# Causal mask moved from two TensorE additions to a GpSimd select behind the exponential, with a third buffer for probabilities and for query/key parts

## The chip, the cores and the metric

One core of one Trainium2 chip runs the whole program. The metric is the device time of one execution in microseconds; for the kernel before the change three executions gave 4331.35, 4341.38 and 4343.31, with a median of 4341.38 us.

## The reference

Eight sequences of 1024 tokens, 256 channels, 16 heads of 16 channels pass through two attentions and a mixture of experts, all in float32:

```
# first attention (numerator from rotated, denominator from unrotated queries and keys)
attn_num = exp(q_rot @ k_rot.T / 4);  attn_den = sum(exp(q @ k.T / 4), over all keys)
attn = where(causal == 0, 0, attn_num / attn_den);  y = attn @ v;  out = y @ w_out.T + b_out
...
# second attention: latent keys and values, softmax over the causal scores only
scores = where(causal, q @ k.T / 4, -inf);  attn = softmax(scores);  out = (attn @ v) @ Wo.T
...
# experts: the argmax of four gate logits picks one MLP of 1024 hidden channels per token
```

The layer input is added back after both attentions; each is preceded by a normalization.

## The kernel before

**Stages.** `build_sequences` does both attentions for the eight sequences; `build_experts` then sorts tokens by expert and runs the MLPs. The change lies in the first. Its work is one list of items, made by `attention`, `project_first`, `project_second`, `finish` and `maxima`; every engine walks the same list in the same order and does its own share of each item. While sequence q is in one attention, the projections of the next one are spread between the attention's items. The loop over `items_of_loop` is one period: first attention of one sequence (a = 0), then the second attention (a = 1) of the sequence before it.

**Steps.** Each attention has four groups of four heads, and each group twelve steps (`STEPS`): a half of 512 queries and a block of 128 keys. Eight of the twelve lie on the diagonal: their query ranges are 512, 384, 256 and 128 wide and begin at their key block. A step is

- `num`: TensorE writes key-by-query scores for four heads into PSUM (two slots for widths 512 and 384, one for 256 and 128; the ring has three slots for all users). On a diagonal step each head's score matmul (L769) is followed by a second matmul (L773), identity times a 128x128 table of 0 and -1e30, that adds the mask to the first 128 queries. ScalarE then takes the exponential into `prob` (L873).
- `pv`: TensorE multiplies `prob` with the values into `o_bank` (L813), one step behind its `num`; `prob` has two buffers. After the last step of a half, `o_bank` is copied out and `ot` turns it (L826).
- a = 0 also has `den`: 16 score tiles per group, whose exponentials ScalarE sums (L781, L884). a = 1 also has `max`: TensorE makes query-by-key scores (L795) with a mask matmul of its own (L798), VectorE takes row maxima (L1125), `mx` and `maxrow` turn them and send them by DMA into three extra rows of the queries; the first `num` of the next group waits for that DMA.

**Projections.** A unit is 128 channels of queries or keys. `proj` makes it, `swap` and `sine` and `cosine` rotate it; GpSimd's share is one product with the cosine table (L915), which stands at `proj` in its queue. VectorE splits each unit, plain and rotated for a = 0, into three bfloat16 `parts` (`split`, L1018 to L1022); SP writes them to DRAM (`parts`, L552) and reads them back stacked per group (`group`, L505). `parts` has two buffers, so a split waits for the DMAs of the job two earlier. SP is one queue in list order: a `group` waits for all parts written so far and for `pv` of the group that used the buffer.

**Residual.** SP loads the layer input again (`residual`, L532), GpSimd adds the bias to all 2048 elements of a partition in one instruction (L904), and VectorE adds the output projection to it (`op`, L1090).

Of the kernel before, what the change touches and what calls it, by code (L numbers as in the profile page):

```python
# [13 lines left out]
P = 128  # L14
D = 256
# [16 lines left out]
SLOTS = 3  # L32

# [102 lines left out]
def attention(a, q, beside):  # L136
# [12 lines left out]
    for s in range(NALL):  # L149
# [24 lines left out]
    items += [("pv", a, NALL - 1, q), ("ot", a, GROUPS - 1, 1, q)]  # L174
# [77 lines left out]

class Plan:
# [4 lines left out]
    def __init__(self, items):  # L258
# [5 lines left out]
        self.slot = number(lambda x: x[0] in self.USE_SLOT)  # L264
        self.bank = number(lambda x: x[0] in ("ot", "mx"))
# [47 lines left out]
def build_sequences(nc, x, wqkv, wout, bout, norms, wq, wdkv, wuk, wuv, wo, lnp, gate, gate_b,  # L313
# [5 lines left out]
    with ExitStack() as ctx:  # L319
# [26 lines left out]
        mask_sb = sb("mask_sb", [P, 2, P], BF16)  # L346
# [14 lines left out]
        parts = sb("parts", [P, 2, PARTS, T], BF16)  # L361
# [6 lines left out]
        prob = sb("prob", [P, 2, GROUP * HALF])  # L368
# [7 lines left out]
        mrow = sb("mrow", [GROUP * TT, 2, P])  # L376
# [21 lines left out]
        parts_out = [sem(f"parts_out{i}") for i in range(2)]  # L398
        stack_in = [sem(f"stack_in{i}") for i in range(2)]
        pv_done = sem("pv_done")  # L400
        o_drained = sem("o_drained")
# [36 lines left out]
        def run(items, early):  # L438
# [55 lines left out]
            with nc.Block(no_gpsimd_drain=True) as block:  # L494

                @block.sync
                def _(sp):
# [11 lines left out]
                    out_count = [0, 0]  # L509
                    for item in items:  # L510
# [29 lines left out]
                        elif kind == "parts":  # L540
# [10 lines left out]
                            for t in range(PARTS):  # L551
                                sp.dma_start(scratch[row, 8 * blk:8 * blk + 8, t],  # L552
                                             parts[:, job % 2, t, :]).then_inc(parts_out[job % 2], 16)
                            out_count[job % 2] += 16 * PARTS
                        elif kind == "group":
                            if item == ("group", 0, 2, 0):
                                for dst, src in late_consts:
# [5 lines left out]
                                                     and k[2] % NSTEP == NSTEP - 2, item)  # L563
# [3 lines left out]
                            for i in range(2):  # L567
                                if out_count[i]:
                                    sp.wait_ge(parts_out[i], out_count[i])
# [33 lines left out]
                    for i in range(2):  # L603
                        if out_count[i]:
                            sp.wait_ge(parts_out[i], out_count[i])
                        if plan.stack_total[i]:
# [14 lines left out]
                def _(pe):  # L621
# [89 lines left out]
                    for item in items:  # L711
# [35 lines left out]
                        elif kind == "num":  # L747
# [4 lines left out]
                            diagonal = lo == kb * P  # L752
# [12 lines left out]
                            for k in range(heads):  # L765
# [18 lines left out]
                        elif kind == "max":  # L784
# [6 lines left out]
                            for k in range(2 if w <= HALF else 1):  # L791
                                lhs = head(turned, g % 2, 0, j + k, STACK)[:, qb * P:(qb + 1) * P]
                                for at in range(0, w, HALF):
# [5 lines left out]
                                                        mask_sb[:, 1, :], start=False, stop=True)  # L799
                            give(item, last)  # L800
                        elif kind == "pv":
# [10 lines left out]
                            for j in range(GROUP):  # L812
# [3 lines left out]
                                    prob[:, plan.pv[item] % 2, j * HALF:j * HALF + w],  # L816
# [21 lines left out]
                def _(act):  # L838
                    for item in items:
# [23 lines left out]
                        elif kind == "num":  # L863
# [8 lines left out]
                            dst = prob[:, n % 2, heads * part * HALF:heads * (part + 1) * HALF]  # L872
# [26 lines left out]
                def _(pool):  # L899
                    for item in items:  # L900
                        kind, q = item[0], item[-1]
                        if kind == "residual":
                            pool.wait_ge(residual_landed, 16 * (plan.residual[item] + 1))
                            nc.gpsimd.tensor_tensor(xs_of(q)[:, :, :], xs_of(q)[:, :, :], bout_sb[:].unsqueeze(1).to_broadcast([P, TT, D]),  # L904
                                                    ALU.add).then_inc(bias_added, 1)
                        elif kind == "proj":

                            n = plan.unit[item]
                            wait_drained(pool, item)
# [9 lines left out]
                def _(dve):  # L919
# [85 lines left out]
                    def split(item):  # L1005
# [4 lines left out]
                        par = job % 2  # L1010
# [15 lines left out]
                    for item in items:  # L1026
# [56 lines left out]
                        elif kind == "op":  # L1083
                            h = item[2]
                            if item[1] == 0 and h == 0:
                                dve.wait_ge(bias_added, plan.residual[("residual", q)] + 1)
# [41 lines left out]
                        elif kind == "mx":  # L1128
# [5 lines left out]
                            nc.vector.tensor_scalar(mrow[:, 0, :], t_bank[0:GROUP * TT, 0:P], -1.0, None,  # L1134
                                                    ALU.mult).then_inc(t_drained, 1)
                            dve.wait_ge(t_drained, plan.bank[item] + 1)
                            link(nc.vector.tensor_copy(mpart[:, 0, :], mrow[:, 0, :]))
                            link(nc.vector.tensor_tensor(mrow[:, 1, :], mrow[:, 0, :], mpart[:, 0, :], ALU.subtract))
                            link(nc.vector.tensor_copy(mpart[:, 1, :], mrow[:, 1, :]))
                            nc.vector.tensor_tensor(mpart[:, 2, :], mrow[:, 1, :], mpart[:, 1, :],  # L1140
# [421 lines left out]
```

## Time and profile before

| | |
|---|---|
| median of three executions | 4341.38 us |
| profiled execution | 4340.19 us |
| its span on the engines | 4338.4 us (1.8 us lie around it) |
| TensorE busy | 3648.8 us, 84% of the span |
| ScalarE, VectorE, GpSimd busy | 2435.6, 2135.0, 365.2 us |
| granted TensorE clock over the span | 0.937 |

The attentions end near 3740 us; sorting and experts fill the rest. From about 750 us on the attention stage repeats every 450 us or so. Matmuls overlap in the pipeline, so a matmul's duration holds its latency too; the distance from one start to the next is what it occupies.

### The profile page before, as it was taken

To read this page: it belongs to the slowest core of one execution; us is meant where nothing else is said; L and a number is where in the kernel's file an instruction comes from. 1 tells how busy PE (TensorE), PEld (TensorE's weight loads), DVE (VectorE), ACT (ScalarE), POOL (GpSimd) and SP (SyncE) were. 2 spreads that over 40 slices of the span, in tenths; PEclk is the share of its full clock that TensorE was granted. 3 is DMA by queue.
4 is the path that set the end of the run, shared out by engine and by line. 5 is a ranking of instruction groups with operands and counts; after the bars stand their busy time and mean duration, and the time that the engine had idled before them with its cause. 6 is when DMAs were issued, how large, how long until landed. Compare 5 with 4: busy or idle time off the path is not lost. (4 is left out here: it accounts for less than half of the span.)

```text
span 4338.4 us, 56901 instructions
## 1 busy us (share of the span) xinstructions
PE 3648.8 (84%) x21744; PEld 1812.5 (42%) x21744; DVE 2135.0 (49%) x3744; ACT 2435.6 (56%) x3791; POOL 365.2 (8%) x218
## 2 busy tenths in 40 slices
PE   3877888888888878887888888888888778599999
PEld 2223333333343334333433333333333333388888
DVE  4431567356644575357536653556255756432121
ACT  1888853885377636874587448754785233222322
POOL 1000000010000000000000000000000000023332
PEclk8999999999899989999999999999999888789999
DMA  5435322732253325432541244324532122221111
GB/s 115 97 80 101 70 53 58 142 60 59 51 124 69 71 60 108 79 71 60 105 88 44 58 104 93 69 50 87 114 71 53 23 52 50 90 66 53 53 56 40
DMA packets 185181, 319.75 MB, mean 74 GB/s; under 512 B 28142, under 2 KB 62191, under 8 KB 183792
## 3 DMA queue, kind: packets, MB, share of 16 engines
q1 hardware_dynamic: 175952, 289.35, 30.8%
q0 software_dynamic: 8960, 26.75, 2.0%
q8 instruction: 176, 2.88, 0.3%
q14 instruction: 93, 0.76, 0.1%
HBM read 214.43 MB, written 102.37 MB: 73 GB/s over the span
## 5 line engine op out<-in xcount | busy, mean ns | idle before, releaser
L873 ACT ACTIVATE prob<-slot 128x1024 f32<-128x1024 f32 (+2 forms) x1280 | 1190.2, 939 | 1184.5 <-PE slot L773 657.4
L884 ACT ACTIVATE slot<-slot 128x1024 f32<-128x1024 f32 x1024 | 1045.9, 1022 | 80.3 <-PE slot L781 80.1
L769 PE MATMUL slot<-turned 99*128 99x512 bf16 (+6 forms) x3072 | 829.4, 344 | 236.9 <-DVE maxes L1125 60.9
L1125 DVE TENSOR_REDUCE maxes<-slot 128x1 f32<-128x768 f32 (+7 forms) x768 | 707.9, 954 | 339.8 <-PE slot L798 336.5
L781 PE MATMUL slot<-plain 96*128 96x512 bf16 x2048 | 620.4, 394 | 126.2 <-ACT slot L884 69.6
L813 PE MATMUL o_bank<-prob,vs 128*17 128x512 f32 (+3 forms) x6144 | 687.1, 522 | 10.2 <-DVE o_sb L1147 5.3
L769 PEld LDWEIGHTS slot<-turned 96*128 96x128 bf16 (+1 forms) x3072 | 281.2, 101 | 691.2 <-issue 168.3
L795 PE MATMUL slot<-turned 96*128 96x512 bf16 (+3 forms) x1536 | 411.7, 347 | 151.5 <-DVE maxes L1125 79.2
L773 PE MATMUL slot<-mask_sb,idb 128*128 128x128 bf16 x2048 | 403.7, 225 | 0.0
L915 POOL TENSOR_TENSOR tmp<-tmp,table_sb 128x1024 f32<-128x1024 f32 x64 | 159.2, 2488 | 2438.5 <-ACT tmp L856 1378.8
L781 PEld LDWEIGHTS slot<-plain 96*128 96x128 bf16 x2048 | 149.0, 99 | 449.4 <-ACT slot L884 187.6
L795 PEld LDWEIGHTS slot<-turned 96*128 96x128 bf16 x1536 | 128.2, 102 | 442.3 <-DVE maxes L1125 146.9
L1391 PE MATMUL h_ps<-xgt,w_now 128*128 128x256 f32 x1120 | 249.1, 381 | 0.0
L1403 PE MATMUL y_ps<-w_sb,hst 128*128 x1120 | 247.3, 379 | 0.0
L798 PE MATMUL slot<-mask_sb,idb 128*128 128x128 bf16 x1024 | 232.0, 235 | 0.0
L1403 PEld LDWEIGHTS y_ps<-w_sb,hst 128*128 128x128 f32 x1120 | 212.8, 190 | 28.9
L1391 PEld LDWEIGHTS h_ps<-xgt,w_now 128*128 128x128 f32 x1120 | 211.4, 191 | 27.6
L773 PEld LDWEIGHTS slot<-mask_sb,idb 128*128 128x128 bf16 x2048 | 206.5, 101 | 27.2 <-issue 19.5
L1480 DVE TENSOR_TENSOR yo<-y_ps,yo 128x256 f32<-128x256 f32 x70 | 29.7, 425 | 381.2 <-PE y_ps L1403 381.2
L813 PEld LDWEIGHTS o_bank<-prob,vs 128*17 128x17 f32 x6144 | 104.6, 97 | 255.2 <-issue 213.8
L1428 ACT ACTIVATE xgt<-x_ps,norms_sb 128x256 f32<-128x256 f32 x70 | 29.4, 471 | 303.9 <-PE x_ps L1378 303.9
L884 ACT ACTIVATION_READ_ACCUMULATOR slot<-slot 128x1 f32 x1024 | 199.5, 195 | 0.0
(155 smaller groups left out, 3363.8 us busy)
## 6 DMA issues: line engine op xcount, KB each, us to landing
head_parts<-parts SPq DMA_DIRECT2D x288, 256.0 KB
turned<-head_parts SPq DMA_DIRECT2D x448, 128.0 KB, 8.3
plain<-head_parts SPq DMA_DIRECT2D x224, 128.0 KB, 7.0
turned<-head_parts SPq DMA_DIRECT2D x64, 384.0 KB, 6.1
turned<-head_parts SPq DMA_DIRECT2D x64, 256.0 KB, 6.6
plain<-head_parts SPq DMA_DIRECT2D x32, 384.0 KB, 4.5
xs<-in_x SPq DMA_DIRECT2D x9, 1024.0 KB, 17.8
plain<-head_parts SPq DMA_DIRECT2D x32, 256.0 KB, 5.3
```

The lines of the kernel that those rows point to most:

```text
L769: last = nc.tensor.matmul(dst, head(turned, g % 2, 1, j, rows_)[:, kb * P:(kb + 1) * P], head(turned, g % 2, 0, j, rows_)[:, lo:lo + w], s ...
L773: last = nc.tensor.matmul(dst[:, 0:P], idb[:], mask_sb[:, 0, :], start=False, stop=True)
L781: last = nc.tensor.matmul(slot[:, cols], head(plain, g % 2, 0, j, STACK)[:, qb * P:(qb + 1) * P], head(plain, g % 2, 1, j, STACK)[:, cols] ...
L795: nc.tensor.matmul(slot[:, k * HALF + at:k * HALF + end], lhs, head(turned, g % 2, 1, j + k, STACK)[:, at:end], start=True, stop=end < w)
L798: last = nc.tensor.matmul(slot[:, k * HALF + w - P:k * HALF + w], idb[:], mask_sb[:, 1, :], start=False, stop=True)
L813: last = nc.tensor.matmul(o_bank[32 * j:32 * j + HD + 1, lo - half * HALF:HALF], vs_of(a, q)[:, kb, GROUP * g + j, :], prob[:, plan.pv[ite ...
L873: nc.scalar.activation(dst.rearrange("p (h n) -> p h n", h=heads)[:, :, 0:w], slot[:].rearrange("p (h n) -> p h n", h=heads)[:, :, 0:w], A ...
L884: nc.scalar.activation(slot[:], slot[:], ACT.Exp, scale=SCALE, accum_out=sums[:, qb, h:h + 1]).then_inc(drained(item), 1)
L915: nc.gpsimd.tensor_tensor(cosq, qs[n % 2], table_sb[:, 0, :], ALU.mult).then_inc(cos_done, 1)
L1125: nc.vector.reduce_max(maxes[:].rearrange("p (j t) -> p j t", t=TT)[:, j:j + heads, qb], slot[:].rearrange("p (h n) -> p h n", h=heads)[:, ...
L1391: last = nc.tensor.matmul(h_ps[:, m, :], w1_now[:, k % 2, at:at + P], xgt[:, k % 2, c, :], start=c == 0, stop=c == DC - 1)
L1403: last = nc.tensor.matmul(y_ps[j][:, 0:D], hst[:, k % 2, m, j * P:(j + 1) * P], w.rearrange("p e n -> p (e n)"), start=m == 0, stop=m == H ...
```

## The change

1. `num` no longer adds a mask. The 2048 matmuls of L773 are gone; the other mask matmuls, those of `max`, stay.
2. Behind the exponentials of a diagonal step GpSimd runs one `affine_select` in place on `prob`: in the first 128 queries of each of four heads it keeps what is on or below the diagonal and writes 0 elsewhere. There are 512 of them, on 4x128 float32 elements a partition. `pv` of a diagonal step waits for it through the semaphore `masked`.
3. `pv` runs two steps behind its `num`, `ot` three, with three buffers of `prob`.
4. The bias is added in two halves at step 16, and each `op` waits only for its own half; the first `op` moves from step 16 to 17.
5. GpSimd's product with the cosine table stands at `sine`, one step later in the list.
6. `parts` has three buffers (`JOBS`). To make room, `mrow` has one row and is updated in place, the mask table is halved, and the scratch for descriptors of GpSimd's DMAs is 8192 bytes a partition instead of the default.

```diff
+PROBS = 3
+JOBS = 3
...
-             (13, ("residual", q)), (16, ("op", 0, 0, q)), (18, ("op", 0, 1, q)),
+             (13, ("residual", q)), (16, ("bias", 0, q)), (16, ("bias", 1, q)), (17, ("op", 0, 0, q)), (18, ("op", 0, 1, q)),
...
-        if s >= 1:
-            own.append(("pv", a, s - 1, q))
-        if s >= 2 and closes(s - 2):
-            own.append(("ot", a, (s - 2) // NSTEP, STEPS[(s - 2) % NSTEP][0], q))
+        if s >= 2:
+            own.append(("pv", a, s - 2, q))
+        if s >= 3 and closes(s - 3):
+            own.append(("ot", a, (s - 3) // NSTEP, STEPS[(s - 3) % NSTEP][0], q))
...
-    items += [("pv", a, NALL - 1, q), ("ot", a, GROUPS - 1, 1, q)]
+    items += [("pv", a, NALL - 2, q), ("pv", a, NALL - 1, q), ("ot", a, GROUPS - 1, 1, q)]
...
-                                    head(turned, g % 2, 0, j, rows_)[:, lo:lo + w], start=True, stop=not diagonal)
-                                if diagonal:
-                                    last = nc.tensor.matmul(dst[:, 0:P], idb[:], mask_sb[:, 0, :],
-                                                            start=False, stop=True)
+                                    head(turned, g % 2, 0, j, rows_)[:, lo:lo + w], start=True, stop=True)
...
+                            if diagonal(s):
+                                pe.wait_ge(masked, plan.masked[("num", a, s, SCORE_SLOTS[i] - 1, q)] + 1)
...
-                            if part == 0 and n >= 2:
-                                act.wait_ge(pv_done, n - 1)
+                            if part == 0 and n >= PROBS:
+                                act.wait_ge(pv_done, n - PROBS + 1)
...
+                        elif item in plan.masked:
+                            a, s = item[1:3]
+                            for k in range(SCORE_SLOTS[s % NSTEP]):
+                                wait_drained(pool, ("num", a, s, k, q))
+                            n = plan.pv[("pv", a, s, q)]
+                            block_ = prob[:, n % PROBS, :].rearrange("p (h n) -> p h n", h=GROUP)[:, :, 0:P]
+                            nc.gpsimd.affine_select(block_, block_, [[0, GROUP], [1, P]], ALU.is_ge, 0.0, base=0,
+                                                    channel_multiplier=-1).then_inc(masked, 1)
+                        elif kind == "sine":
...
-                            if job >= 2:
-                                dve.wait_ge(parts_out[par], 16 * PARTS * (job // 2))
+                            if job >= JOBS:
+                                dve.wait_ge(parts_out[par], 16 * PARTS * (job // JOBS))
...
-                            if item[1] == 0 and h == 0:
-                                dve.wait_ge(bias_added, plan.residual[("residual", q)] + 1)
+                            if item[1] == 0:
+                                dve.wait_ge(bias_added, 2 * plan.residual[("residual", q)] + h + 1)
...
-    nc = bacc.Bacc("TRN2", target_bir_lowering=False, num_devices=1)
+    nc = bacc.Bacc("TRN2", target_bir_lowering=False, num_devices=1, dynamic_dma_scratch_size=8192)
```

TensorE at the end of a second attention and the start of the next first attention, before (17x512, 17x384, 17x256 and 17x128 are `pv`, `t_bank` is `ot`):

```order
L769 MATMUL slot<-turned 128x128
L773 MATMUL slot<-mask_sb,idb 128x128
L813 MATMUL o_bank<-prob,vs 17x256 x4
L813 MATMUL o_bank<-prob,vs 17x128 x4
L826 MATMUL t_bank<-idf,o_sb 128x128 x4
L769 MATMUL slot<-turned 128x512
```

The same place now (lines are ten or so further down):

```order
L778 MATMUL slot<-turned 128x256 x4
L821 MATMUL o_bank<-prob,vs 17x512 x4
L778 MATMUL slot<-turned 128x128 x4
L821 MATMUL o_bank<-prob,vs 17x384 x4
L821 MATMUL o_bank<-prob,vs 17x256 x4
L821 MATMUL o_bank<-prob,vs 17x128 x4
L834 MATMUL t_bank<-idf,o_sb 128x128 x4
L778 MATMUL slot<-turned 128x512 x2
```

The last scores are followed by three steps of `pv` instead of two, and the four mask matmuls between the scores are gone.

GpSimd's queue over a first attention and what follows it, before:

```order
L915 TENSOR_TENSOR tmp<-tmp,table_sb 128x1024 x8
L904 TENSOR_TENSOR xs<-xs,bout_sb 128x2048
```

The corresponding stretch now, from before the bias of one sequence to the next products with the cosine table:

```order
L922 AFFINE_SELECT prob<-prob 128x4x128 x16
L913 TENSOR_TENSOR xs<-xs,bout_sb 128x1024 x2
L922 AFFINE_SELECT prob<-prob 128x4x128 x8
L933 TENSOR_TENSOR tmp<-tmp,table_sb 128x1024 x2
L922 AFFINE_SELECT prob<-prob 128x4x128 x3
L933 TENSOR_TENSOR tmp<-tmp,table_sb 128x1024
```

The selects, the bias and the products now wait for each other in one queue.

## Rows read from the trace of the kernel before

**Rows 1.** The page: busy time of the engines.

```profile
PE 3648.8 (84%) x21744; PEld 1812.5 (42%) x21744; DVE 2135.0 (49%) x3744; ACT 2435.6 (56%) x3791; POOL 365.2 (8%) x218
```

**Rows 2.** Busy time by stretch: a first attention, a second one; clock third from the end.

```profile
850.00:1050.00 200.00, 173.07 (x1045) 71.19 (x1043) 97.69 (x187) 155.22 (x254) 13.91 (x5) 0.97 0.37 77
1050.00:1200.00 150.00, 118.27 (x771) 51.17 (x770) 106.31 (x156) 57.20 (x64) 7.93 (x3) 0.91 0.18 44
```

**Rows 3.** Groups of instructions: count, busy us, mean ns, idle before them.

```profile
L884 ACT ACTIVATE slot<-slot 128x1024 f32<-128x1024 f32 x1024 | 1045.9, 1022 | 80.3 <-PE slot L781 80.1
L773 PE MATMUL slot<-mask_sb,idb 128*128 128x128 bf16 x2048 | 403.7, 225 | 0.0
L1019 DVE TENSOR_TENSOR rest<-tmp,parts 128x1024 f32<-128x1024 f32 x96 | 142.0, 1480 | 3.3
L904 POOL TENSOR_TENSOR xs<-xs,bout_sb 128x2048 f32<-128x2048 f32 x7 | 31.6, 4513 | 736.2 <-DMA xs<-in_x 736.2
```

**Rows 4.** Waits of all engines: us in total, times, longest us.

```profile
ACT prob L873 <- PE slot L773: 657.4, 342, 82.8
DVE parts L1018 <- DMA head_parts<-parts: 103.9, 17, 15.2
PE slot L795 <- DVE maxes L1125: 79.2, 109, 5.7
PE slot L781 <- ACT slot L884: 69.6, 195, 0.5
DVE xs L1090 <- POOL xs L904: 44.1, 5, 10.4
PE slot L769 <- DMA turned<-max_parts: 36.7, 11, 4.9
```

**Rows 5.** Timeline, end of a second attention: start, duration, instruction, wait.

```profile
1230.23 0.22 PE L773 MATMUL slot<-mask_sb,idb 128*128 128x128 bf16 x1
1230.29 0.22 PE L769 MATMUL slot<-turned 99*128 99x128 bf16 x1
...
1230.50 0.63 PE L813 MATMUL o_bank<-prob,vs 128*17 128x256 f32 x8
1230.94 0.60 ACT L873 ACTIVATE prob<-slot 128x512 f32<-128x512 f32 x1 [0.59 <-PE slot L773]
...
1231.59 0.41 PE L813 MATMUL o_bank<-prob,vs 128*17 128x128 f32 x8 [0.47 <-ACT prob L873]
```

**Rows 6.** Timeline in a second attention, a split waiting for the parts' DMA.

```profile
1591.89 4.10 SPq L505 DMA_DIRECT2D turned<-head_parts  x9
1596.17 16.42 SPq L552 DMA_DIRECT2D head_parts<-parts  x9
...
1606.82 0.69 DVE L1018 CAST parts<-tmp 128x1024 bf16<-128x1024 f32 x1 [7.86 <-DMA head_parts<-parts]
...
1611.28 0.50 PE L795 MATMUL slot<-turned 96*128 96x384 bf16 x1 [5.68 <-DVE maxes L1125]
```

**Rows 7.** Busy time by stretch around that wait; clock third from the end.

```profile
1600.00:1610.00 10.00, 2.66 (x18) 1.28 (x18) 3.08 (x4) 2.65 (x3) 0.00 (x0) 0.60 0.56 180
1610.00:1620.00 10.00, 8.68 (x40) 3.72 (x41) 5.88 (x8) 2.05 (x2) 0.00 (x0) 0.54 0.25 79
```

**Rows 8.** GpSimd's instructions by line: duration ns min/median/max.

```profile
L435 POOL MEMSET turned<- x2: 3506/3506/3506, 0.7 to 4.2; 3x4096 bf16 x2
L915 POOL TENSOR_TENSOR tmp<-tmp,table_sb x64: 2341/2350/3241, 34.9 to 3490.0; 128x1024 f32<-128x1024 f32 x64
```

**Rows 9.** A VectorE and a GpSimd instruction that overlap; then the VectorE line's durations.

```profile
1588.58 3.26 DVE L1022 TENSOR_TENSOR parts<-rest,parts 128x1024 bf16<-128x1024 f32 x1
1588.35 2.41 POOL L915 TENSOR_TENSOR tmp<-tmp,table_sb 128x1024 f32<-128x1024 f32 x1 [11.98 <-ACT tmp L856]
L1019 DVE TENSOR_TENSOR rest<-tmp,parts x96: 1224/1226/3269, 35.5 to 3497.7; 128x1024 f32<-128x1024 f32 x96
```

**Rows 10.** GpSimd's gathers in the expert stage (L1347): from issue to landing.

```profile
DMA to landing us min/median/max: 3.2/3.4/5.3
```

More of the change, by code:

```diff
@@ L250, in items_of_all, with diagonal @@
     return items + placed(items_of_last(), B - 2) + placed(items_of_end(), B - 1), len(first)
+def diagonal(s):
+    half, kb, lo, w = STEPS[s % NSTEP]
+    return lo == kb * P
 class Plan:
@@ L264, in __init__ @@
         self.slot = number(lambda x: x[0] in self.USE_SLOT)
+        self.masked = number(lambda x: x[0] == "num" and diagonal(x[2]) and x[3] == SCORE_SLOTS[x[2] % NSTEP] - 1)
         self.bank = number(lambda x: x[0] in ("ot", "mx"))
@@ L360, in build_sequences @@
         rest = sb("rest", [P, T])
-        parts = sb("parts", [P, 2, PARTS, T], BF16)
+        parts = sb("parts", [P, JOBS, PARTS, T], BF16)
         vs = [sb(f"vs{a}", [P, TT, HEADS, HD + 1]) for a in range(2)]
@@ L375, in build_sequences @@
         maxes = sb("maxes", [P, GROUP * TT])
-        mrow = sb("mrow", [GROUP * TT, 2, P])
+        mrow = sb("mrow", [GROUP * TT, P])
         mpart = sb("mpart", [GROUP * TT, PARTS, P], BF16)
@@ L397, in build_sequences @@
         onehot_ready = sem("onehot_ready")
-        parts_out = [sem(f"parts_out{i}") for i in range(2)]
+        parts_out = [sem(f"parts_out{i}") for i in range(JOBS)]
         stack_in = [sem(f"stack_in{i}") for i in range(2)]
         pv_done = sem("pv_done")
+        masked = sem("masked")
         o_drained = sem("o_drained")
@@ L507, in load_stack @@
                             at += n
-                    out_count = [0, 0]
+                    out_count = [0] * JOBS
                     for item in items:
@@ L552, in _ @@
                                 sp.dma_start(scratch[row, 8 * blk:8 * blk + 8, t],
-                                             parts[:, job % 2, t, :]).then_inc(parts_out[job % 2], 16)
-                            out_count[job % 2] += 16 * PARTS
+                                             parts[:, job % JOBS, t, :]).then_inc(parts_out[job % JOBS], 16)
+                            out_count[job % JOBS] += 16 * PARTS
                         elif kind == "group":
@@ L562, in _ @@
                             prior = plan.last_before(lambda k: k[0] == "pv" and k[2] // NSTEP % 2 == par
-                                                     and k[2] % NSTEP == NSTEP - 2, item)
+                                                     and k[2] % NSTEP == NSTEP - 3, item)
                             if prior:
                                 sp.wait_ge(pv_done, plan.pv[prior] + 1)
-                            for i in range(2):
+                            for i in range(JOBS):
                                 if out_count[i]:
@@ L602, in _ @@
                     sp.wait_ge(s_const, 16 * (len(consts) + len(late_consts)))
-                    for i in range(2):
+                    for i in range(JOBS):
                         if out_count[i]:
                             sp.wait_ge(parts_out[i], out_count[i])
+                    for i in range(2):
                         if plan.stack_total[i]:
@@ L751, in _ @@
                             heads = GROUP // SCORE_SLOTS[i]
-                            diagonal = lo == kb * P
                             rows_ = STACK + PARTS * a
@@ L901, in _ @@
                         kind, q = item[0], item[-1]
-                        if kind == "residual":
-                            pool.wait_ge(residual_landed, 16 * (plan.residual[item] + 1))
-                            nc.gpsimd.tensor_tensor(xs_of(q)[:, :, :], xs_of(q)[:, :, :], bout_sb[:].unsqueeze(1).to_broadcast([P, TT, D]),
+                        if kind == "bias":
+                            pool.wait_ge(residual_landed, 16 * (plan.residual[("residual", q)] + 1))
+                            half = xs_of(q)[:, 4 * item[1]:4 * item[1] + 4, :]
+                            nc.gpsimd.tensor_tensor(half, half, bout_sb[:].unsqueeze(1).to_broadcast([P, TT // 2, D]),
                                                     ALU.add).then_inc(bias_added, 1)
-                        elif kind == "proj":
-                            n = plan.unit[item]
-                            wait_drained(pool, item)
+                        elif item in plan.masked:
[7 more added lines that the diff above has]
+                        elif kind == "sine":
+                            n = plan.unit[("proj", *item[1:])]
+                            wait_drained(pool, ("proj", *item[1:]))
                             tables = plan.last_before(lambda k: k[0] == "table", item)
@@ L1009, in split @@
                         n = plan.unit[("proj", a, u, q)]
-                        par = job % 2
+                        par = job % JOBS
                         src = rot if rotated else qs[n % 2]
@@ L1525 @@
     at = np.arange(P)
-    keys_first = np.where(at[:, None] > at[None, :], MASKED, 0.0)
-    mask = np.stack([keys_first, keys_first.T], 1)
+    mask = np.where(at[:, None] < at[None, :], MASKED, 0.0)
     before = np.stack([at[:, None] < at[None, :], np.ones((P, P), bool)], 1).astype(f32)
```

20 lines of the change are left out of this document (10 added, 10 removed).

## The prediction

> **What bounds the kernel now.** I read the page's busy times first, then the stretches, then the waits, then the timeline at the places that the change touches. TensorE is busy 84% of the span [rows 1], and in a first attention 173 of 200 us, where ScalarE has 155 us [rows 2]. In a second attention it is 118 of 150 us with VectorE at 106 us and ScalarE at 57. So TensorE leads nearly everywhere, but no engine is alone on the path: three PSUM slots tie TensorE to whoever drains them, and TensorE's own waits are many and short (195 waits of together 69.6 us for a denominator's exponential, 109 of 79.2 us for a maximum) [rows 4]. The reader is to see two things. First, ScalarE began an exponential late 342 times because it waited for the very mask matmul that goes away [rows 4]: there TensorE's time passes straight through. Second, some stalls are long and have a cause of their own, a DMA or a queue, and these can be removed whole.
>
> **Masks off TensorE.** A mask matmul is booked at 225 ns [rows 3], but its successor starts 0.06 us behind it (1230.23 to 1230.29) [rows 5]. All 2048 are worth 2048 x 0.06 = 123 us at most at full clock. What passes through directly: the diagonal steps of one group take 12 slots with 32 masks, 2.67 a slot; 342 waits x 2.67 x 0.06 = 55 us, and 57 with the few stretches at half clock. Of the other 1135 masks (68 us) TensorE was ahead of its drains or the drains were not waiting; I let a fifth count, 14 us. Sum: -71 us. Bounds: -123 if TensorE alone is the path, -25 if the drains take back more than half of the direct part.
>
> **The price of a select.** The trace has no `affine_select`. From below: GpSimd's memset writes 4096 elements in 3.506 us, 0.86 ns each, which makes 0.44 us for 512. From above: its two-input product takes 2.35 us for 1024 elements, 2.3 ns each, 1.18 us for 512 [rows 8]; the bias, 4.51 us for 2048, agrees with 2.2 ns [rows 3]. A select reads one operand, writes one and evaluates a condition; I take 1.0 us, nearer to the product, and keep both ends. 512 selects make GpSimd about 510 us busier; with 365 us now it is far from being a bound. What matters is latency and order.
>
> The Trainium skill (GPSIMD Engine Reference, Engine selection) calls GpSimd about half as fast as VectorE on two inputs and roughly at line rate on one. VectorE's two-input subtraction of 1024 elements at 1.226 us against the product's 2.35 us agrees with the first half of that. By the second half a select would be an estimated 0.5 us, the sum below about 20 us better.
>
> **Where the select is covered and where not.** `pv` of step s now stands behind `num` of step s+2. In a first attention two to four denominators of 1.0 us on ScalarE [rows 3] lie in every step, so a select of 1.0 us is covered by two whole steps. If that cover were gone, each of 256 selects would cost its 1 us.
>
> At the end of each of the 16 attentions there is no cover: TensorE goes from the last scores through three `pv` and the turn. Before, the last `pv` waited 0.47 us for an exponential that ended at 1231.54 and began at 1231.59 [rows 5]. Now a select and a second handover lie between, 1.1 us: 16 x 1.1 = +18 us (0.5 to 1.3 us each: +8 to +21).
>
> Inside a second attention the first steps of a group have neither denominators nor maxima. The second exponential of step 12 ends at a time E; its slot is needed for step 14, whose four 256-wide matmuls take 4 x 0.11 us (twice 0.06 and less, by width) = 0.45 us, and then `pv` of step 12 stands there while its select ends at E + 1.1. That is 0.65 us, and some 0.4 us again one step later, for 3 boundaries x 8 sequences: 24 x 1.0 = +24 us (0 to +35).
>
> TensorE also used the wait for the maxima's DMA (11 waits of 36.7 us [rows 4]) to run `pv` of the step before the last; that `pv`, 0.63 us in [rows 5], now stands behind the wait: 11 x 0.65 = +7 us.
>
> **One queue, one port.** GpSimd works in list order. A select can sit behind a product with the cosine table (2.35 us, 64 of them) or behind the bias. The product sits one step behind its projection, so it seldom waits itself; the bias sits at step 16, and steps 16 to 19 are off the diagonal, so a late residual DMA holds no select unless it is late by four steps. Collisions with VectorE are visible: a subtraction of 1.226 us (median) took 3.26 us when it started 0.23 us behind a GpSimd product, and ended 1.08 us after it; the line L1019 has a mean of 1480 ns against a median of 1226, 96 x 0.254 = 24 us lost beside only 64 GpSimd products [rows 3, 9]. With 512 selects of 1 us GpSimd is busy with them 14% of the 3.6 ms; some 800 VectorE instructions of this kind (casts, two-input operations, normalizations) would meet one about 110 times and lose half of it, 55 us of VectorE time, of which VectorE, idle about half the time, passes on a quarter, 14 us; the other way round a few selects come late. I take +15 us (5 to 35).
>
> The Trainium skill (SBUF — State Buffer, Who interferes with whom) has the rule: VectorE instructions with two SBUF inputs, and those in its two-port modes, contend with GpSimd for one pair of ports that is held for a whole instruction. It speaks against this change, and the 3.26 us row agrees with it; with no such lock the sum would be 15 us better.
>
> **Third buffer for parts.** VectorE waited 17 times, 103.9 us together, for the parts' DMA [rows 4]. At 1598.96 to 1606.82 it stood 7.86 us in front of a cast while SP was busy with nine issues over 16.42 us; maxima stood behind it and TensorE lost 5.68 us at 1611.28 [rows 6]. The job three earlier had landed by 1591.89, when SP, which waits for all parts written so far, went on to a group load [rows 6]; so with a third buffer the wait is gone and VectorE is through before TensorE's next slot is needed. Along the timeline such a stall comes once a period, six of about 5.2 us (the longest 5.7 [rows 4]) and one of 3.4: -34 us. What follows it is a stretch at a granted clock of 0.54 (1610 to 1620), mostly the lower of the two levels, 1.2 GHz, after ten microseconds in which TensorE was busy 2.66 us [rows 7]; over the whole of a second attention the clock is 0.91 [rows 2]. VectorE sets the pace there in part, so I count only 2 us a time, -12 us. Sum -46 us (-15 to -75).
>
> **Bias in halves.** VectorE waited 5 times, 44.1 us, for the bias [rows 4]. The first half is there 2.25 us (half of 4.51 [rows 3]) earlier, 5 x 2.25 = 11 us, and the first `op` stands a step later, by which I add 3 us: -14 us (-5 to -20).
>
> **At nothing.** The smaller scratch: a gather lands 3.4 us behind its issue [rows 10] and eight are issued ahead, so few are under way at once; if the scratch held fewer than these, gathers would come late and the experts slow down. `mrow` in place has the same instructions. `ot` keeps its distance to `pv`.
>
> **Sum.** -71 + 18 + 24 + 7 + 15 - 46 - 14 = -67 us, from the profiled execution's 4340.2 us: 4273 us. The median run, 4341.4, is 1 us away, so both serve.
>
> **The rivals.** Measured against no change, about 0.3% (13 us) is what this kernel's measurement can tell.
>
> *Everything TensorE gives up comes off*, and selects are cheap: -123 - 60 (parts) - 14 + 8 + 0 + 7 + 5 = -177, 4163 to 4215 us. For it: 84% busy. Against it: 155 of 200 us of ScalarE beside it [rows 2]. Chance 0.17.
>
> *The drains keep the pace.* Only 25 us of the masks and 20 of the parts pass through, with the costs as above: -25 - 20 - 5 + 64 = +14, about 4330 to 4354 us. For it: the short waits for ScalarE and VectorE. Chance 0.10.
>
> *The third buffer does nothing*, as SP's queue, in which a group load waits for all parts, holds the next thing anyway: 4273 + 46 = 4319 us. Against it: SP issued the earlier job in time. Chance 0.08.
>
> *Slower: the select is late at every diagonal step of a second attention.* At 2.2 us, dearer than any row suggests or held by the port, the ends cost 16 x 2.3 = 37, the boundaries 24 x 3.7 = 90, the port 30: 164 with the 7 us, against -131: 4373 us. It decides from about 1.8 us a select. Chance 0.10.
>
> *The forecast* has 0.55, and its own range is 4225 to 4320 us.
>
> **How the numbers follow.** Faster by over 0.3%: the forecast, the first rival and most of the third, 0.78. Within: most of the second, 0.11. Slower: the last and a rest, 0.11. The range takes in the forecast, the second rival's better half, the third, and the near part of the first: 4190 to 4345 us.
>
> **What would show it.** L773 gone and no dearer L769. A select between 0.5 and 1.2 us. `pv` waiting for GpSimd at the 16 ends and at the group boundaries of second attentions, some 1 us each, and hardly in first ones. VectorE's waits for the parts' DMA near zero, and no stall of 5 us with a stretch at half clock behind it. ScalarE busy for a larger share of a first attention. The expert stage as long as before, near 600 us. I am wrong if TensorE waits for selects in first attentions too, or if its waits for ScalarE and VectorE grow by what the masks gave.

## The result

| | median us | ratio to the kernel before, 95% interval |
|---|---|---|
| before, in the same runs | 4336.36 | |
| changed | 4224.34 | 0.9745 (0.9723 to 0.9767) |

The change takes off 2.55%, 111 us (101 to 120). The forecast was 67 us, 4273 us; the range, 4190 to 4345, holds the time. The profiled execution has a span of 4222.2 us at a mean granted clock of 0.946, against 4338.4 us and 0.937.

The page of the changed kernel, to be laid beside [rows 1]:

```profile
PE 3506.3 (83%) x19696; PEld 1674.4 (40%) x19696; DVE 2173.2 (51%) x3744; ACT 2427.5 (57%) x3791; POOL 745.5 (18%) x738
```

TensorE has 2048 matmuls fewer and is still busy 83% of the span. VectorE is busy 38 us more with the same 3744 instructions; 35 of them go with the selects, as it is busy 2138.4 us in the changed kernel without them (noselect, below).

The stretches of [rows 2] would hold later work now, as everything is earlier. So here is one whole first attention and the second one behind it, before (two lines) and now (two lines); the clock is third from the end:

```profile
784.00:1032.00 248.00, 218.34 (x1319) 92.93 (x1317) 118.31 (x243) 201.74 (x335) 13.91 (x5) 0.99 0.38 78
1032.00:1235.00 203.00, 164.32 (x1087) 72.40 (x1087) 127.13 (x180) 86.80 (x100) 10.79 (x4) 0.92 0.35 77
```

```profile
761.00:1011.00 250.00, 215.98 (x1189) 88.50 (x1191) 119.27 (x240) 202.20 (x336) 36.12 (x38) 0.96 0.36 78
1011.00:1196.00 185.00, 149.87 (x967) 61.19 (x960) 132.52 (x183) 84.58 (x98) 36.24 (x36) 0.97 0.36 86
```

This first attention is no shorter, its clock is 0.96 where it was 0.99, and ScalarE is busy 81% of it as before, not for a larger share as the prediction expected. The second attention is 18 us shorter, with a clock of 0.97 where it was 0.92. The expert stage is as long as before: from the last turn of an attention to the end 606.6 us then and 605.0 us now.

The selects by line (duration ns min/median/max, then what they wait for and who waits for them):

```profile
L922 POOL TENSOR_SCALAR_AFFINE_SELECT prob<-prob x512: 636/637/1642, 93.0 to 3615.2; 128x512 f32<-128x512 f32 x171
...
  ACT prob L881: 2703.2, 474
  DVE maxes L1143: 47.3, 6
who waited for it (us, times):
  PE o_bank L821: 4.3, 14
```

A select takes 0.64 us, in the lower half of the 0.44 to 1.18 us that the rows of before had left open, and TensorE waited for one 14 times, 4.3 us in all. The 64 us that the prediction had put down for late selects, a pushed `pv` and the port are hardly there. The end of a second attention, against [rows 5]:

```profile
1192.14 0.60 ACT L881 ACTIVATE prob<-slot 128x512 f32<-128x512 f32 x1 [0.29 <-PE slot L778]
...
1192.81 0.64 POOL L922 TENSOR_SCALAR_AFFINE_SELECT prob<-prob 128x512 f32<-128x512 f32 x1 [0.25 <-ACT prob L881]
...
1193.59 0.41 PE L821 MATMUL o_bank<-prob,vs 128*17 128x128 f32 x8 [0.26 <-POOL prob L922]
```

The select does stand in the chain, but TensorE waits 0.26 us where it waited 0.47 us: the longer tail of `pv`, which now also holds the step before, runs beside exponential and select.

TensorE's waits, against the PE lines of [rows 4], and what is left of VectorE's wait for the bias:

```profile
PE slot L787 <- ACT slot L892: 98.5, 239, 0.6
PE slot L801 <- DVE maxes L1143: 57.7, 112, 4.4
PE slot L778 <- DMA turned<-max_parts: 33.9, 10, 3.6
DVE xs L1108 <- POOL xs L913: 5.1, 1, 5.1
```

The wait for the denominators' exponentials has grown from 69.6 to 98.5 us, that for the maxima has shrunk from 79.2 to 57.7 us. VectorE's waits for the parts' DMA (103.9 us) are gone, and those for the bias have shrunk from 44.1 us to one of 5.1 us. So the question is not where an expected gain went, but which of the six edits made it, and whether it was the one in the title.

### The profile page after: what moved, and what is told of

It reads as the page before. It is cut to its first block and busy times, and to the rows that moved or that the text cites. A ratio compares the mean times of both kernels' runs of the same rounds, so it can differ in the third digit from the quotient of the medians.

```text
span 4222.2 us, 53950 instructions
## 1 busy us (share of the span) xinstructions
PE 3506.3 (83%) x19696; PEld 1674.4 (40%) x19696; DVE 2173.2 (51%) x3744; ACT 2427.5 (57%) x3791; POOL 745.5 (18%) x738
## 5 line engine op out<-in xcount | busy, mean ns | idle before, releaser
L778 PE MATMUL slot<-turned 99*128 99x512 bf16 (+6 forms) x3072 | 733.9, 342 | 231.9 <-DVE maxes L1143 65.5
L922 POOL TENSOR_SCALAR_AFFINE_SELECT prob<-prob 128x512 f32<-128x512 f32 x512 | 379.9, 743 | 2751.5 <-ACT prob L881 2703.2
L787 PE MATMUL slot<-plain 96*128 96x512 bf16 x2048 | 619.4, 396 | 171.2 <-ACT slot L892 98.5
L821 PE MATMUL o_bank<-prob,vs 128*17 128x512 f32 (+3 forms) x6144 | 677.2, 517 | 15.9 <-ACT o_sb L903 11.6
L778 PEld LDWEIGHTS slot<-turned 96*128 96x128 bf16 (+1 forms) x3072 | 237.4, 101 | 668.7 <-issue 170.0
L801 PE MATMUL slot<-turned 96*128 96x512 bf16 (+3 forms) x1536 | 401.4, 340 | 119.6 <-DVE maxes L1143 57.7
L804 PE MATMUL slot<-mask_sb,idb 128*128 128x128 bf16 x1024 | 223.3, 227 | 0.0
L1461 ACT ACTIVATE hst<-h_ps,b_sb 128x256 f32<-128x256 f32 x280 | 117.6, 471 | 135.5 <-PE h_ps L1409 135.5
```

The lines of the kernel that those rows point to most:

```text
L778: last = nc.tensor.matmul(dst, head(turned, g % 2, 1, j, rows_)[:, kb * P:(kb + 1) * P], head(turned, g % 2, 0, j, rows_)[:, lo:lo + w], s ...
L787: last = nc.tensor.matmul(slot[:, cols], head(plain, g % 2, 0, j, STACK)[:, qb * P:(qb + 1) * P], head(plain, g % 2, 1, j, STACK)[:, cols] ...
L801: nc.tensor.matmul(slot[:, k * HALF + at:k * HALF + end], lhs, head(turned, g % 2, 1, j + k, STACK)[:, at:end], start=True, stop=end < w)
L804: last = nc.tensor.matmul(slot[:, k * HALF + w - P:k * HALF + w], idb[:], mask_sb[:], start=False, stop=True)
L821: last = nc.tensor.matmul(o_bank[32 * j:32 * j + HD + 1, lo - half * HALF:HALF], vs_of(a, q)[:, kb, GROUP * g + j, :], prob[:, plan.pv[ite ...
L922: nc.gpsimd.affine_select(block_, block_, [[0, GROUP], [1, P]], ALU.is_ge, 0.0, base=0, channel_multiplier=-1).then_inc(masked, 1)
```

## The experiments

All ratios are to the kernel before, run beside each kernel on the same chip; "us" is the ratio's distance from one times 4335. The runs fall into four sets, with a median of the kernel before of 4336 us (the result), 4335 us (the first four runs below), 4332 us (noselect, masks_on_pe, near_pv, maxima_unmasked) and 4322 us (the rest). Each ratio is known to some 6 to 10 us, so a difference between two kernels of different sets is known to some 13 us only; that holds for every comparison with the changed kernel.

**Theory and rival.** Theory A is the prediction's: TensorE leads, so the mask work passes through (71 us), the buffer brings 46, the bias 14, and the selects and the port cost 64. Theory B: the gain is in the long stalls (buffer, bias, distance of `pv`), and the masks are worth little wherever they are made.

**Third buffer alone.**

```diff
-        parts = sb("parts", [P, 2, PARTS, T], BF16)
+        parts = sb("parts", [P, JOBS, PARTS, T], BF16)
...
```

> The kernel before with the third buffer for parts alone (mrow with one row and the smaller scratch go with it, to make room); masks stay on TensorE. Theory A (the buffer takes away VectorE's wait of 5 to 8 us once a period and the half-clock stretch behind it): 46 us below before, the waits of L1018 for the parts' DMA near zero. Rival (SP's queue holds the next thing): within 13 us of before, with a new wait of TensorE for the stacked loads.

Measured 0.9883 (0.9867 to 0.9898), -51 us. VectorE waits in front of L1018's cast for ScalarE alone, and the clock goes from 0.937 to 0.947. Theory A's term stands.

**Masks away, nothing in their place, on the kernel before.**

```diff
-                                    head(turned, g % 2, 0, j, rows_)[:, lo:lo + w], start=True, stop=not diagonal)
-                                if diagonal:
-                                    last = nc.tensor.matmul(dst[:, 0:P], idb[:], mask_sb[:, 0, :],
-                                                            start=False, stop=True)
+                                    head(turned, g % 2, 0, j, rows_)[:, lo:lo + w], start=True, stop=True)
```

> The kernel before without the 2048 mask matmuls of the scores and with nothing in their place (the numerator's causal mask is left out inside the diagonal blocks). It prices the removal alone. Theory A (TensorE's time passes straight through where ScalarE waited for the mask matmul): -71 us. Rival 1 (TensorE is the whole path): -123 us. Rival 2 (the drains take it back, above all ScalarE in first attentions): -25 us, with TensorE's waits for ScalarE grown by half.

Measured 0.9947 (0.9932 to 0.9961), -23 us: the second rival's number. Theory A's largest term falls. This kernel leaves out the causal mask inside the diagonal blocks of the scores, so it computes other values; its expert stage, whose work depends on them, takes 608.0 us against 606.6, so the price is not blurred by that. Two waits of the kernel before that [rows 4] does not hold:

```profile
ACT prob L873 <- PE slot L769: 522.5, 310, 10.0
PE slot L769 <- DVE tmp L1067: 44.2, 40, 2.2
```

The same waits in this kernel (line numbers are three lower):

```profile
PE slot L792 <- DVE maxes L1122: 91.1, 137, 5.6
PE slot L778 <- ACT slot L881: 88.8, 209, 0.6
PE slot L769 <- DVE tmp L1064: 52.8, 40, 2.9
...
ACT prob L870 <- PE slot L769: 1141.2, 602, 78.4
```

TensorE waits 12 us more for maxima, 19 for denominators (28%, not the half that the rival named) and 9 for the rotation. ScalarE's exponentials still wait for scores 1141 us, against 1180 with masks (657.4 on L773 [rows 4] and 522.5 on L769), 39 us less. The account of the profiled execution: its span is 33 us shorter; TensorE's busy time fell from 3648.8 to 3563.0 us, 86 us, and its time outside matmuls grew by 53 us. So of the 123 us 53 became waits and 33 gain, and the 37 us by which the busy time fell too little are slower work: the granted clock fell from 0.937 to 0.928, some 78 us more at the lower of its two levels (2 x 0.009 x 4320), half of which, 39 us, is what that costs. This is an estimate, as it takes 0.06 us for every matmul.

**Bias alone.**

```diff
-             (13, ("residual", q)), (16, ("op", 0, 0, q)), (18, ("op", 0, 1, q)),
+             (13, ("residual", q)), (16, ("bias", 0, q)), (16, ("bias", 1, q)), (17, ("op", 0, 0, q)), (18, ("op", 0, 1, q)),
...
```

> The kernel before with the bias in two halves at step 16 and the first op at step 17, nothing else. Theory A (TensorE felt the late bias five times): -14 us. Rival (the x DMA's landing, 18 us behind its issue, sets the end and the rest is hidden): within 5 us of before.

Measured 0.9926 (0.9912 to 0.9940), -32 us, more than twice the forecast. The wait for the bias is gone altogether, where half an instruction earlier would have left a part (in the changed kernel, 5.1 us). Laid pass by pass beside the kernel before, four of the five first attentions that had the wait are 6 to 9 us shorter each, the other passes the same within 3: the stall of 3 to 4 us and as much again behind it. The clock is 0.943.

**The changed kernel with two buffers for parts.**

```diff
-JOBS = 3
+JOBS = 2
```

> The changed kernel with two buffers for parts. Theory A: the buffer is worth in the changed kernel what it is worth alone, so 46 us above the changed kernel, 66 below before. Rival (with the masks gone TensorE reaches the stall sooner and waits longer there): 55 us or more above the changed kernel.

Measured 0.9922 (0.9905 to 0.9939), so the third buffer is worth 77 us in the changed kernel, 51 alone; the rival, 55 or more, holds. The stall has grown where the rival put it:

```profile
PE slot L801 <- DVE maxes L1143: 94.2, 114, 7.6
PE slot L787 <- ACT slot L892: 92.5, 225, 0.6
```

The longest wait for a maximum is 7.6 us against 5.7 [rows 4] and 4.4 with the third buffer, and the clock is 0.932 against 0.946.

**The changed kernel without selects.**

```diff
-                            if diagonal(s):
-                                pe.wait_ge(masked, plan.masked[("num", a, s, SCORE_SLOTS[i] - 1, q)] + 1)
...
-                            nc.gpsimd.affine_select(block_, block_, [[0, GROUP], [1, P]], ALU.is_ge, 0.0, base=0,
-                                                    channel_multiplier=-1).then_inc(masked, 1)
```

> The changed kernel without the 512 selects and without TensorE's wait for them (the numerator's causal mask inside the diagonal blocks is left out). It prices the selects. As the prediction has it (latency at the ends and group boundaries of second attentions, and the port): 50 us or more below the changed kernel. Rival (a select of 0.64 us is covered by the second step of distance, as TensorE's 14 waits of 4.3 us say): within 10 us of the changed kernel.

Measured 0.9774 (0.9752 to 0.9796) against 0.9745 with selects: they cost nothing that can be measured. The prediction's costs for latency, boundaries and port (57 of its 64 us) are refuted. The kernel leaves out the mask inside the diagonal blocks; its expert stage takes 604.8 us against 605.0.

**The changed kernel with the masks back on TensorE.**

```diff
-                                    head(turned, g % 2, 0, j, rows_)[:, lo:lo + w], start=True, stop=True)
+                                    head(turned, g % 2, 0, j, rows_)[:, lo:lo + w], start=True, stop=not diagonal(s))
+                                if diagonal(s):
+                                    last = nc.tensor.matmul(dst[:, 0:P], idb[:], keys_mask,
+                                                            start=False, stop=True)
...
```

> The changed kernel with the 2048 mask matmuls back on TensorE and no selects: what is left of the change is the distance of two steps, the third buffers and the halves of the bias. If the masks are worth in company what they are worth alone (25 us on before): 25 us above the changed kernel. Rival (once the long stalls are gone TensorE leads more, and the masks count for more): 50 us or more above. If the distance of two steps costs by itself, it shows as the rest against before less 51 (parts) less 32 (bias), which would be 4252.

Measured 0.9772 (0.9751 to 0.9793), -99 us: 12 us behind the changed kernel, with intervals that overlap. Neither the 25 nor the 50 us. The edit of the title is worth some 12 us of the 111, and that much is not clear of the noise. The closest comparison is within one set of runs: with masks on TensorE 0.9772, with no mask of the scores at all (noselect) 0.9774, so in this company the 2048 matmuls cost nothing. (To make room for the mask table the scratch is 7936 bytes here.) Its clock is the highest of all, 0.955; from 110 to 3600 us TensorE is busy longer than in the changed kernel and gets through 2008 matmuls more (first row; second row the changed kernel):

```profile
110.00:3600.00 3490.00, 2977.82 (x18840) 1291.37 (x18840) 1925.38 (x3267) 2248.07 (x3393) 190.53 (x77) 0.96 0.35 76
```

```profile
110.00:3600.00 3490.00, 2896.91 (x16832) 1161.94 (x16824) 1960.84 (x3269) 2247.58 (x3394) 561.46 (x581) 0.95 0.35 76
```

Both let ScalarE do 2248 us of work in the same stretch: the same pace.

**pv near, selects kept.**

```diff
-PROBS = 3
+PROBS = 2
...
-        if s >= 2:
-            own.append(("pv", a, s - 2, q))
+        if s >= 1:
+            own.append(("pv", a, s - 1, q))
...
```

> The changed kernel with pv one step behind its num again and two buffers of prob, selects kept. If the second step of distance is what covers the select: 40 us or more above the changed kernel, and TensorE waits for GpSimd at most diagonal steps. Rival (the exponential is early enough and the select short): within 10 us.

Measured 0.9914 (0.9894 to 0.9935), 73 us above the changed kernel. TensorE's longest row of waits is now GpSimd, with a clock of 0.929:

```profile
PE o_bank L821 <- POOL prob L922: 92.5, 120, 1.8
PE slot L787 <- ACT slot L892: 80.8, 195, 0.6
```

120 waits of 512 selects, not most of them, but enough.

**pv far alone, and pv near with masks on TensorE.** The first is the kernel before with the distance and the third `prob` buffer; the second is masks_on_pe with `pv` one step behind.

> The kernel before with pv two steps behind its num and three buffers of prob (the smaller scratch makes room); masks stay on TensorE, no selects, parts and bias as before. If the parts of the change add up, it is what masks_on_pe leaves over: 100 less 51 less 32, so 17 us below before. If the distance serves the select alone: within 13 us of before.

> The kernel before with the third buffer for parts and the bias in halves (and the cosine product at sine), pv one step behind, masks on TensorE. If the two add up: 83 us below before, about 4250. If they free the same time twice: 60 us or less below. Against near_pv, 4295, which differs from it only by where the mask is made, it shows what a select costs without the second step: 45 us if they add up.

Measured 0.9936 (0.9912 to 0.9960), -28 us, where 17 or nothing was expected, and 0.9833 (0.9811 to 0.9856), -72 us, between the 83 of a plain sum and the 60 of a double count; the cosine product at `sine`, which no run prices by itself, is in this 72. So the distance is worth 28 us alone, and some 27 in company (99 less 72, across two sets of runs; the two profiled spans are 21 us apart), although no select needs it. With `pv` near, moving the masks to GpSimd costs 35 us (0.9833 to 0.9914); with `pv` far it brings 12.

Where each part works is seen in the profiled executions. A first attention is counted from ScalarE's first to its last exponential of denominators, a second one as the time up to the next; the six of each between about 585 and 3300 us are added up:

| kernel | six first attentions, us | six second attentions, us |
|---|---|---|
| before | 1513 | 1199 |
| nomask_alone | 1505 | 1189 |
| parts3_alone | 1502 | 1157 |
| bias_alone | 1482 | 1200 |
| far_alone | 1483 | 1199 |
| near_masks_on_pe | 1484 | 1154 |
| masks_on_pe | 1476 | 1145 |
| changed | 1483 | 1136 |

The buffer acts in second attentions. The halves of the bias and the distance each take some 30 us off the first attentions when they are alone, but with buffer and bias in place the distance takes off only 8 there and 9 in the second ones. So "28 alone, 27 in company" is not the same time twice; the parts alone, 51 + 32 + 28 = 111, stand against the 99 of masks_on_pe, hardly outside the noise.

**A further step: the maxima's masks go too.**

```diff
-                                last = nc.tensor.matmul(slot[:, k * HALF + w - P:k * HALF + w], idb[:],
-                                                        mask_sb[:], start=False, stop=True)
...
```

> A further step on the changed kernel: the 1024 mask matmuls of the maxima (L804) go too, with nothing in their place. The row's shift is then the maximum over all keys of the blocks up to the diagonal one, which the softmax divides out again. At 0.06 us each they occupy 61 us of TensorE. If second attentions are bound by TensorE: 40 us below the changed kernel. If VectorE's reductions set the pace there (0.95 us a tile, 4 to a step), as the score masks' small worth suggests: 10 to 25 us below.

Measured 0.9742 (0.9719 to 0.9765): 61 us of TensorE's work for nothing, where 40 us, or 10 to 25, were expected. Its clock is 0.931.

**Filling the waits.** After these runs a third theory was open: that the granted clock gives the removed work back.

```diff
+                    def fill(key, n):
+                        slot = take(key)
+                        for _ in range(n):
+                            nc.tensor.matmul(slot[:, 0:P], idb[:], idb[:], start=True, stop=True)
...
```

> The changed kernel with 130 small matmuls a sequence (identity times identity into a PSUM slot that the next real matmul overwrites) placed ahead of three waits for DMAs in second attentions, where TensorE stood 2.4, 3.4 and 5.1 us a period. They fill the waits and change nothing else. If the granted clock is what gives back the removed mask work: the time at the lower clock (460 us of the span in the changed kernel, 381 with masks on TensorE) falls to about 380 and the kernel is 15 to 35 us faster than the changed one. If the drains set the pace: the clock rises and the time stays within 10 us. If the waits are shorter than the filling: slower by up to 20 us.

> The same filling in the kernel whose maxima have no mask matmuls either, where the time at the lower clock was 586 us. If the clock gave back what these 61 us of matmuls were worth: 30 us or more below the changed kernel, and the fastest of all. If not: within 10 us of maxima_unmasked, 4218.

Measured 0.9800 (0.9777 to 0.9822), 24 us slower than the changed kernel, and 0.9762 (0.9741 to 0.9784), 9 us behind maxima_unmasked with intervals that overlap. The waits that were filled are not gone but about halved, here in the first kernel:

```profile
PE slot L808 <- DMA turned<-head_parts: 18.0, 12, 8.0
PE slot L784 <- DMA turned<-max_parts: 16.6, 10, 3.4
```

They were 39.1 and 33.9 us in the changed kernel, so 38 us of waits went and TensorE is busy 51 us more: the filling was longer than what it filled, the third case named. The clock rose from 0.946 to 0.949 and from 0.931 to 0.947. In the second case about 135 us less at the lower level bought no time, but the 130 matmuls a sequence cost some too, so this weakens the theory that the clock sets the time and does not decide it.

What can be said is where removed matmuls went. "Removed" is their number times 0.06 us, "slower work" what the busy time fell too little, and the last column half of the added time at the lower level, from the two granted clocks; all are of the profiled executions, and the first is an estimate:

| from, to | removed us | busy fell by | waits grew by | span | slower work | by the clock |
|---|---|---|---|---|---|---|
| before, nomask_alone | 123 | 86 | 53 | -33 | 37 | 39 |
| masks_on_pe, changed | 123 | 82 | 82 | +1 | 41 | 38 |
| masks_on_pe, noselect | 123 | 73 | 72 | 0 | 50 | 51 |
| changed, maxima_unmasked | 61 | 3 | 0 | -4 | 58 | 63 |

The last two columns agree within 5 us. So what was removed came back partly as waits and partly as slower work, and in the last row as slower work alone. This is an account and not a cause: that the time would have been won at an unchanged clock is not shown, and filled_unmasked speaks against it.

None of the further kernels is clearly faster than the changed one; maxima_unmasked, 0.9742, equals it.

## Why the prediction was right, and where it was not

The sum was right in direction and its range held, but it was 44 us short, and that it was not worse is luck: two terms that were both wrong, -71 for the masks and +64 for the selects, left -7 for the edit of the title, where -12 was measured. The shortfall is in the other parts.

| step | forecast us | measured us | by |
|---|---|---|---|
| masks off TensorE | -71 | -23 alone; -12 with selects in their place | nomask_alone; masks_on_pe against changed |
| selects late, `pv` behind a DMA wait, port | +64 | nothing measurable | noselect |
| third buffer for parts | -46 | -51 alone, -77 in company | parts3_alone; parts2 |
| bias in halves | -14 | -32 | bias_alone |
| distance of `pv` | 0 (not a term) | -28, -27 | far_alone; near_masks_on_pe to masks_on_pe |
| smaller scratch | 0 | expert stage 1.6 us shorter | the two profiles |
| cosine product at `sine` | 0 (not a term) | not measured by itself | in near_masks_on_pe |

In the order near_masks_on_pe, masks_on_pe, changed the gain reads 72 + 27 + 12 = 111, each of the last two known to some 13 us.

**The bound.** "TensorE leads nearly everywhere" read busy time, and busy time did not set the span: masks_on_pe and the changed kernel have profiled spans of 4221.5 and 4222.2 us, and TensorE is busy 82 us more in the first. The prediction did name the short waits, and gave the case in which the drains keep the pace 0.10; for the masks that case was the true one.

**Masks.** The step that failed is "there TensorE's time passes straight through". 342 waits of ScalarE for the mask matmul say that TensorE was late at that moment; they do not say that ScalarE was needed earlier. When the matmuls went, TensorE's waits grew by 53 us and its clock fell (nomask_alone). The prediction had named growing waits for ScalarE and VectorE as the sign of being wrong, and for this term it was.

**Price and cover of a select.** The price was taken at 1.0 us, nearer to the two-input product; it is 0.64. The Trainium skill (GPSIMD Engine Reference, Engine selection) has one-input work at roughly line rate, and the measured 0.637 us for 512 elements is nearer to the 0.5 us estimated from it than to the two-input rows. With it the wait worked out for a boundary falls from 1.0 to about 0.3 us and that for an end from 1.1 to about 0.75 us, and the ends also gain the extra `pv` in the tail, which the prediction saw only as something to run through; measured are 14 waits of 4.3 us in all. That the distance covers the select was right: near_pv shows what it costs without.

**Port.** With the selects VectorE's busy time rises by 35 us (noselect to changed), against 55 forecast. The line that the prediction had looked at is not where it shows: L1019's mean is 1480 ns before [rows 3], 1523 ns now and 1522 ns without selects. It shows most in the second cast of a split, without and with selects:

```profile
L1028 DVE CAST parts<-rest 128x1024 bf16<-128x1024 f32 x96 | 66.0, 687 | 1.4
```

```profile
L1039 DVE CAST parts<-rest 128x1024 bf16<-128x1024 f32 x96 | 80.3, 836 | 1.4
```

So the collisions are there, as the Trainium skill (SBUF — State Buffer, Who interferes with whom) has it for VectorE's two-input instructions and two-port modes, but none of it measurably reaches the end (noselect).

**Buffer and bias.** The buffer's mechanism was right. For the bias the place was right and the amount was not: 11 of the 44.1 us were to go, and all went in bias_alone. Both sizes were short also because the stretch behind a stall was counted at 2 or 0.6 us a time; bias_alone shows 6 to 9 us for a stall of 3 to 4, and in the changed kernel the buffer's stall would have been longer (7.6 us).

**Distance.** It was taken as cover for the select and given no worth of its own. Trace rows of before that would have told it were few: `pv` hardly ever waited visibly (8 waits of 1.8 us for an exponential). With masks on TensorE in both, some 27 us come from it. The clock goes with it in far_alone (median of the executions 0.946, against 0.940 beside it); from near_masks_on_pe to masks_on_pe it is 0.952 and 0.955, too close to count on. Alone it shortens the first attentions as much as the bias in halves does, though VectorE still waits 56.9 us for the bias there; why is not shown, nor is which wait it shortens.

## What to carry to other kernels

Price a removal by removing it with nothing in its place: 123 us of matmuls between short waits were worth 23. Look for the few stalls of several microseconds and their queue or buffer first, count what follows the stall too, and expect such a buffer to be worth more once other work is gone. Work handed to a slower engine needs its own step of distance, and the distance may be worth more than the move, as here.

## What was not expected of the hardware

- `affine_select` in place on 128x512 float32 on GpSimd: 0.637 us median, up to 1.64 us beside VectorE.
- Taking matmuls away lowered the granted clock each time: 0.937 to 0.928 (2048 away, before), 0.955 to 0.946 (2048 away, changed), 0.946 to 0.931 (1024 more away); taking stalls away raised it: 0.937 to 0.947 (buffer) and to 0.943 (bias). Executions of the kernel before lie between 0.936 and 0.940 beside these last two. With matmuls away, those that stayed took 37 to 58 us longer together (an estimate from the table on filling the waits).
